# Second chunk's projections in the first iteration, query norms earlier, feed-forward begun in the last attention iterations

## The diff under test

In the first iteration the second chunk's K, Q and V products follow the first chunk's, so the second iteration has only its gate product; ScalarE's copies of them stand ahead of the casts of the next weight. The second chunk's rows are normed and turned at the start. Four of the memsets come later, at most four weight loads are in flight, and Wa arrives already in its tile's layout. The query norms are computed before the turn of the decays instead of at the end of the iteration. The quantised rows of feed-forward chunks 0 and 1 are made in attention iterations 31 to 33, the first hidden quarter is computed in iteration 32, and the bias vectors are loaded one iteration sooner. The last chunk's output is finished and stored in two halves.

```diff
 def load_p(n):
+            if n >= 4:
+                e.wait_ge(d_stg[(n - 4) % 16], 16 * ((n - 4) // 16 + 1))
...
 def pe(e):
+        e.wait_ge(s_xn, 2)
+        turn(PBT, XN, 8, s_tx)
...
-                turned(PA, WK, c, s_k)
+                if c != 1:
+                    turned(PA, WK, c, s_k)
...
+                if c == 0:
+                    e.wait_ge(s_xnt, 2)
+                    e.wait_ge(s_kt, 1)
+                    turned(PA, WK, 1, s_k)
...
+                    e.wait_ge(s_qt, 1)
+                    turned(PC, WQ, 1, s_q)
                     for p in range(2):
                         e.wait_ge(s_cast[p], 12)
+                    plain(PB, WV, 0, s_v)
+                    e.wait_ge(s_vb, 1)
+                    plain(PB, WV, 1, s_v)
...
+            if c == NCH:
+                e.wait_ge(s_xqb, 8)
+                e.wait_ge(s_e, 2 * a + 1)
+                turn(PAT, XN, 8, s_tx)
...
-                e.wait_ge(s_stg, c + 1)
+                e.wait_ge(s_qsq, c + 1)
                 e.wait_ge(s_cc, c + 1)
                 e.wait_ge(s_kn, c + 1)
+                for f in range(8):
+                    m = e.matmul(PT[:, 64 + 2 * f:66 + 2 * f], SQ[:, f * 128:(f + 1) * 128],
+                                 ONP[:], start=True, stop=True)
+                m.then_inc(s_pqn, 1)
+                e.wait_ge(s_stg, c + 1)
...
                 turn(PTT, STG, 2, s_tl)
...
-            if c < NCH:
-                e.wait_ge(s_qsq, c + 1)
-                e.wait_ge(s_lt, c + 1)
-                for f in range(8):
-                    m = e.matmul(PT[:, 64 + 2 * f:66 + 2 * f], SQ[:, f * 128:(f + 1) * 128],
-                                 ONP[:], start=True, stop=True)
-                m.then_inc(s_pqn, 1)
+            if c == NCH:
+                hidden(0, 0)
...
 def dve(e):
         front1(0)
         front2(0)
+        front1(1)
         rows(0)
+        front2(1)
+        e.memset(RD[:], 0.0).then_inc(s_init, 1)
+        rows(1)
...
+            if 1 <= c < NCH - 1:
+                rows(c + 1)
             weights(c, 1)
             if c == 0:
                 project(2)
                 project(3)
-            if c + 1 < NCH:
-                rows(c + 1)
...
+            if c == NCH - 1:
+                top(0)
-            if c == NCH + 1:
-                integers()
-                rows(NCH)
...
 def act(e):
         project(0)
...
+        for c in range(2):
+            e.wait_ge(s_k, c + 1)
+            e.copy(out=KT[c][:], in_=PA[:]).then_inc(s_kt, 1)
         project(1)
...
             if c == 0:
+                e.wait_ge(s_q, 2)
+                e.copy(out=QT[1][:], in_=PC[:]).then_inc(s_qt, 1)
                 project(2)
...
             weights(c, 3)
+            if c == NCH - 1:
+                centred(0)
             if c == 0:
+                e.wait_ge(s_v, 2)
+                e.copy(out=VB[1][:], in_=PB[:]).then_inc(s_vb, 1)
                 project(3)
```

More of the change, by code:

```diff
@@ L46, in build_program @@
     dWo = nc.dram_tensor("Wo", [E, E], F32, kind="ExternalInput").ap()
-    dWa = nc.dram_tensor("Wa", [E, H], F32, kind="ExternalInput").ap()
+    dWa = nc.dram_tensor("Wa", [128, 128], F32, kind="ExternalInput").ap()
     dAlog = nc.dram_tensor("A_log", [1, H], F32, kind="ExternalInput").ap()
@@ L159, in build_program @@
     XQI = sbB("XQI", [128, E], I8)
+    XQS = sbB("XQS", [128, E // 4], I32)
+    XQT = sbB("XQT", [128, E // 4], I32)
+    bcoln = ["xmx", "tx", "ru", "qx", "mxh", "ssh", "m2h", "sqm", "r2h", "t1", "rm2"]
+    BCOL = {n: sbB("b_" + n, [128, 1]) for n in bcoln}
     B1BC = sbB("B1BC", [128, FF])
@@ L165, in build_program @@
     HSS = [sbB("HSS%d" % i, [128, 4]) for i in range(2)]
-    bcoln = ["xmx", "tx", "ru", "qx", "mxh", "ssh", "m2h", "sqm", "r2h", "t1", "rm2"]
-    BCOL = {n: sbB("b_" + n, [128, 1]) for n in bcoln}
     QS2 = [sbB("QS2_%d" % i, [128, 1]) for i in range(2)]
@@ L334, in load_p, with blocks, store_x, load_xq @@
                 e.wait_ge(s_cast[i % 2], 4 * (k - 2) + i // 2 + 1)
+            if n >= 4:
+                e.wait_ge(d_stg[(n - 4) % 16], 16 * ((n - 4) // 16 + 1))
             dw = W4[k][0] if k < 4 else dWo
             e.dma_start(out=slot(n), in_=dw[i * 128:(i + 1) * 128, :]).then_inc(d_stg[n % 16], 16)
+        def blocks(scratch, r, w, j):
+            return scratch[r * C:(r + 1) * C, j * w:(j + 1) * w].rearrange("(g t) w -> t g w", g=4)
+        def store_x(c):
+            e.wait_ge(s_xq, c + 1)
+            e.dma_start(out=sXQ[c * C:(c + 1) * C, :], in_=XQI[:]).then_inc(d_xw, 16)
+        def load_xq(c):
+            e.wait_ge(d_xw, 16 * c)
+            if c >= 2:
+                e.wait_ge(s_xqt, c - 1)
+            for q in range(4):
+                e.dma_start(out=XQS8[32 * q:32 * q + 32, :].rearrange("t (g w) -> t g w", g=4),
+                            in_=blocks(sXQ, c, 256, q)).then_inc(d_xr, 16)
         load_x(0)
         e.dma_start(out=IDB[:], in_=dIdb).then_inc(d_idb, 16)
[L340 to L343, removed]
         load_x(1)
-        for n in range(16, 32):
+        for n in range(32):
             load_p(n)
@@ L357, in sp @@
                 e.dma_start(out=QZ[64:128, :, 128:256], in_=QT3[a % 2][64:128, :, :]).then_inc(d_qz, 16)
+            if c == NCH:
+                e.wait_ge(s_g, NCH)
+                e.dma_start(out=B1BC[:], in_=dB1.broadcast_to([128, FF])).then_inc(d_bias, 16)
+                e.dma_start(out=B2BC[:], in_=dB2.broadcast_to([128, E])).then_inc(d_bias, 16)
+            if c == NCH + 1:
+                store_x(1)
+                load_xq(1)
             if 1 <= c <= NCH:
@@ L431, in sp @@
                                 in_=blocks(sHQ, b, 1024, q)).then_inc(d_hr, 16)
-            if c + 1 < NCH:
-                e.wait_ge(s_xq, c + 2)
-                e.dma_start(out=sXQ[(c + 1) * C:(c + 2) * C, :], in_=XQI[:]).then_inc(d_xw, 16)
+            if 1 <= c < NCH - 1:
+                store_x(c + 1)
             if b >= 1:
@@ L438, in sp @@
                 load_xb(c + 2)
[L439 to L445, removed]
+            if 1 <= c < NCH - 1:
+                load_xq(c + 1)
             if b >= 0:
@@ L457, in sp @@
                                 in_=blocks(sATG, b, 256, q)).then_inc(d_ar, 16)
-        store_y(NCH - 1)
+        for h in range(2):
+            hf = slice(512 * h, 512 * h + 512)
+            e.wait_ge(s_yout, NCH + h)
+            e.dma_start(out=dy[T - C:T, hf], in_=YOUT[(NCH - 1) % 2][:, hf]).then_inc(d_y[(NCH - 1) % 2], 16)
         e.wait_ge(d_y[0], 16 * (NCH // 2))
-        e.wait_ge(d_y[1], 16 * (NCH // 2))
+        e.wait_ge(d_y[1], 16 * (NCH // 2 + 1))
     def pool(e):
-        e.dma_start(out=WST[0][:, 0:128].rearrange("p (k h) -> p k h", h=H),
-                    in_=dWa.rearrange("(k p) h -> p k h", p=128)).then_inc(d_wa, 16)
+        e.dma_start(out=WST[0][:, 0:128], in_=dWa).then_inc(d_wa, 16)
         e.wait_ge(s_init, 2)
@@ L470, in pool @@
             e.dma_start(out=dst, in_=src).then_inc(d_const, 16)
-        e.wait_ge(s_init, 16)
+        e.wait_ge(s_init, 12)
         for lo, base in ((48, 0), (112, -64)):
@@ L607, in spread, with hidden @@
             m.then_inc(s_pe, 1)
+        def hidden(c, pr):
+            n = 4 * c + pr
+            if n == 0:
+                e.wait_ge(s_xnt, NCH + 1)
+                e.wait_ge(s_wt, 32)
+            elif n == 1:
+                e.wait_ge(s_p, 2 * NCH)
+            else:
+                e.wait_ge(s_hb, n - 1)
+            for ns in range(2):
+                for kt in range(8):
+                    lo = kt * FF + pr * 1024 + ns * 512
+                    m = e.matmul(PH[pr % 2][:, ns * 512:(ns + 1) * 512], XNT[c % 2][:, kt, :],
+                                 W1Q[:, lo:lo + 512], start=(kt == 0), stop=(kt == 7))
+            m.then_inc(s_ph, 1)
         e.wait_ge(d_idb, 16)
@@ L618, in pe @@
                 e.wait_ge(s_xnt, c + 1)
-                if c:
+                if c >= 2:
                     e.wait_ge(s_gb, c)
-                turned(PA, WK, c, s_k)
+                if c != 1:
+                    turned(PA, WK, c, s_k)
                 if c == 0:
@@ L657, in pe @@
                         e.wait_ge(s_cast[p], 8)
-                elif o < 0:
-                    e.wait_ge(s_qt, c)
-                turned(PC, WQ, c, s_q)
+                if c != 1:
+                    turned(PC, WQ, c, s_q)
             if 0 <= a < NCH - 1:
@@ L665, in pe @@
                 else:
-                    e.wait_ge(s_vb, c)
+                    e.wait_ge(s_vb, 2)
                 turn(PBT, KT[a % 2], 8, s_tk)
@@ L670, in pe @@
                     e.wait_ge(s_kt, c + 1)
+                    if c == 1:
+                        e.wait_ge(s_gb, 1)
                 else:
@@ L692, in pe @@
                 if c == 0:
+                    e.wait_ge(s_qt, 1)
+                    turned(PC, WQ, 1, s_q)
                     for p in range(2):
                         e.wait_ge(s_cast[p], 12)
-                if o >= 0:
```

(102 more changed lines are left out.)

14 lines of the change are left out of this document (3 added, 11 removed).

## The computation

```python
xn = _layernorm(x)
# attention branch
q = l2norm(xn @ Wq); k = l2norm(xn @ Wk); v = xn @ Wv       # 16 heads of 64
alpha = exp(-exp(A_log) * softplus(xn @ Wa + dt_bias))
cum_log = cumsum(log(alpha + 1e-08))
l_mat = where(causal, exp(cum_log_i - cum_log_j), 0)
out = ((q @ k.T) * l_mat) @ v
out = out * rsqrt(mean(out * out) + 1e-06) * rms_w           # per head
attn = (out * silu(xn @ Wg)) @ Wo
# feed-forward branch
def bitlinear(x, w, b):
    return activation_quant(rmsnorm(x)) @ weight_quant(w).T + b
ffn = bitlinear(gelu(bitlinear(xn, w1, b1)), w2, b2)
return x + attn + ffn
```

## Baseline

| what | value |
|---|---|
| median of 3 runs | 1766.64 us |
| profiled execution, its own time | 1766.47 us |
| its span (slowest core, core 1) | 1764.9 us |
| TensorE busy | 1651.5 us (94%) |
| VectorE busy | 1305.2 us (74%) |
| ScalarE busy | 1110.5 us (63%) |
| GpSimd busy | 587.2 us (33%) |
| TensorE share of the chain that ended last | 83% |
| TensorE busy, 0 to 68 us | 19.7 us |
| TensorE busy, 712 to 770 us | 27.3 us |

### Profiler output for the unedited kernel

One profiled execution on the slowest core, in us unless ns is written; L12 is line 12 of the kernel. 1 busy time (PEld: TensorE's weight loads), 2 busy tenths in 40 slices (PEclk: granted clock), 3 DMA queues, 4 the chain that ended last, 5 costly groups with the idle time before them and its releaser, 6 DMA issues.

```text
span 1764.9 us, 40803 instructions; the slowest of 8 cores (1753.8 to 1764.9 us)
## 1 busy us (share of the span) xinstructions
PE 1651.5 (94%) x13108; PEld 950.1 (54%) x13108; DVE 1305.2 (74%) x2233; ACT 1110.5 (63%) x1589; POOL 587.2 (33%) x316
## 2 busy tenths in 40 slices
PE   2699999999999999579999999999999999999997
PEld 2477777777778777334444444444444444444443
DVE  5477678997767898577867778686777868777673
ACT  2456666666666666476766667666666766666662
POOL 4255655555565555312122221222212122221210
PEclk9799999999999999789999999999999999999999
DMA  9688666656666655633333333332333333333321
GB/s 301 197 227 232 174 176 170 163 157 174 169 174 176 167 159 161 203 96 106 128 95 115 102 122 113 102 126 93 123 102 117 116 100 117 99 125 106 105 86 62
DMA packets 175922, 248.68 MB, mean 141 GB/s; under 512 B 65888, under 2 KB 119040, under 8 KB 175584
## 3 DMA queue, kind: packets, MB, share of 16 engines
q1 hardware_dynamic: 175200, 245.73, 47.0%
q0 software_dynamic: 512, 0.35, 0.1%
HBM read 172.61 MB, written 64.88 MB: 135 GB/s over the span
## 4 chain that ended last, share of the span: by engine, by line
PE 83%; DVE 4%; issue 4%; SPq 4%; DMA 3%; ACT 2%; DVEq 0%; ACTq 0%
PE PY L777 24%; PE PH L768 24%; PE PYW L806 6%; PE PA L568 6%; PE PA L578 5%; PE PC L568 4%; PE PB L578 4%; SPq L336 3%; DMA W2Q<-Wg 1%; DMA scr_att<-GO 1%; PE PC L598 1%; PE PB L598 1%; PE PB L638 1%; PE PB L641 1%; PE PS L605 1%
## 5 line engine op out<-in xcount | busy, mean ns | idle before, releaser
L768 PE MATMUL PH<-W1Q,XNT 128*128 128x512 fp8e4 x2048 | 451.2, 381 | 13.4 <-DVE XNT L1120 12.0
L777 PE MATMUL PY<-W2Q,HQF 128*128 128x512 fp8e4 x2048 | 455.4, 381 | 5.0 <-DVE HQF L1105 5.0
L768 PEld LDWEIGHTS PH<-W1Q,XNT 128*128 128x128 bf16 x2048 | 201.2, 98 | 258.3 <-issue 19.5
L777 PEld LDWEIGHTS PY<-W2Q,HQF 128*128 128x128 bf16 x2048 | 201.1, 98 | 249.0 <-issue 9.3
L549 POOL TENSOR_TENSOR ATN<-ATBB,RR 128x1024 bf16<-128x1024 bf16 x32 | 60.8, 1901 | 558.5 <-DVE RR L1167 558.5
L1081 DVE SCALAR_TENSOR_TENSOR HG<-PH,A1ALL,B1BC 128x1024 f32<-128x1024 f32 x128 | 163.7, 1279 | 20.6 <-PE PH L768 20.0
L1423 ACT ACTIVATE HQI<-HG,QS 128x1024 int8<-128x1024 f32 x128 | 136.6, 1137 | 45.5 <-DVE QS L1176 45.5
L1088 DVE TENSOR_REDUCE HMX<-HG 128x1 f32<-128x1024 f32 x128 | 155.0, 1211 | 0.3 <-issue 0.3
L1414 ACT ACTIVATE DUMPB<-HG 128x1024 bf16<-128x1024 f32 x128 | 135.3, 1057 | 25.9 <-ACT HG L1408 24.8
L1408 ACT ACTIVATE HG<-HG 128x1024 f32<-128x1024 f32 x128 | 134.8, 1053 | 20.3 <-DVE HG L1081 19.7
L561 POOL TENSOR_TENSOR XB<-X,B2BC 128x1024 f32<-128x1024 f32 x32 | 75.3, 2354 | 214.6 <-DVE YOUT L1194 214.6
(11 more groups left out here) (186 smaller groups left out, 2697.1 us busy)
## 6 DMA issues: line engine op xcount, KB each, us to landing
X<-x SPq DMA_DIRECT2D x64, 512.0 KB, 4.9
WST<-w1t SPq DMA_DIRECT2D x64, 512.0 KB, 4.9
WST<-w2t SPq DMA_DIRECT2D x64, 512.0 KB, 4.1
scr_hq<-HQI SPq DMA_DIRECT2D x128, 128.0 KB, 1.8
HQS<-scr_hq SPq DMA_DIRECT2D x128, 128.0 KB, 3.0
y<-YOUT SPq DMA_DIRECT2D x32, 512.0 KB, 2.7
scr_g<-GO SPq DMA_DIRECT2D x32, 256.0 KB, 3.4
QZ<-QT SPq DMA_DIRECT2D x64, 128.0 KB, 6.0
```

The lines of the kernel that those rows point to most:

```text
L768: m = e.matmul(PH[pr % 2][:, ns * 512:(ns + 1) * 512], XNT[c % 2][:, kt, :], W1Q[:, lo:lo + 512], start=(kt == 0), stop=(kt == 7))
L777: m = e.matmul(PY[:, ns * 512:(ns + 1) * 512], HQF[:, kt, :], W2Q[:, kt * E + ns * 512: kt * E + (ns + 1) * 512], start=(kt == 0), stop=(k ...
```

## Expected

Both stages were taken as bound by TensorE, busy for 94% of the span, so only its waits could yield gains. Start 6, iterations 8, join 18 and end 1.5 sum to 33.5 us, giving 1733 us, range 1720 to 1749.

## Timing with the edit

The kernel needs nearly the same time, 0.35% less.

The kernel after takes 1759.57 us (median; before beside it 1765.6), a ratio of 0.9965 with a 95% interval of 0.9953 to 0.9977: 6.2 us faster by that ratio, and not 33. The ratio leaves out three slow executions (1959.66 us before, 1807.61 and 1823.52 us after, the latter two with one die at a lower granted clock), which the medians include.

The account below looks back on a forecast made before the run.

Parts of the forecast that it names:

- Start: Kernel start: second chunk's K, Q and V move from the second iteration into waits for weights; 6 of 10.8 us counted.
- strongest way to the other side: First gate projection at about 82 us, last exponentials and weights held up, join gains nothing: about 1770 us; slower 0.03.
- Within an iteration: Attention iterations: query norms no longer wait for transposed decays, 12.3 us in all; part returns as waits; 8 us counted.
- Join: Between the two stages: bias from about 733 us, second chunk's input ready early, first chunk's quantisation releases the loop; 18 us.
- End: Kernel end: last output in two halves and an earlier scale gain about 1.5 us.

## Afterwards

### Why the prediction was wrong

**The outcome in one sum.** The kernel is 6.2 us faster because one move gains 11.6 us and another loses about as much. The query norms, put ahead of the turn of the decays, alone bring the kernel before to 1754.58 us (ratio 0.9936). The second chunk's K, Q and V, put into the first iteration, cost 11.7 us: with them back in the second iteration the kernel after falls from 1759.57 to 1747.87 us (ratio 0.9900). By the medians of the cores the join of the two stages and the end gained 4.1 and 2.4 us, the other changes at the start 2.2 us, and the loop is 3.1 us longer than with the norms moved alone.

**Start: a gain of 6 us was counted, 7 us were lost.** The prediction credited 10.8 us for K, Q and V of the second chunk, products of 3.6 us each, and took off 4.8 us for two effects that it named: ScalarE copies the second chunk's product before it casts the next weight, and the emptied second iteration falls back on a chain of decays. Together they took back more than the whole credit; a late first gate product (about 82 us) stood only in its strongest way to the other side.

ScalarE ran its copies and casts in the order in which they are written, so each of three groups of casts waited for two products on TensorE, one behind the other, and no cast waited for its load; the last piece of the gate weight had landed 7 us before ScalarE began on it. The first gate product slid from 67.1 to 73.4 us. With the casts ahead of the copies and nothing else changed it starts at 65.5 us and the kernel takes 1747.99 us.

The credit itself was not there. From the first gate product to the third chunk's K the kernel after takes 24.9 us, against 25.4 before (medians of the cores): of 10.8 us, 0.5 came back. The row of that iteration before, and then after, from the view of stretches (window: length, then busy time of TensorE, its weight loads, VectorE, ScalarE, GpSimd; granted clock, DMA share, GB/s):

```profile
74.30:93.80 19.50, 18.70 (x237) 14.29 (x235) 11.22 (x29) 13.43 (x27) 10.80 (x7) 1.00 0.57 152
```

```profile
81.00:100.80 19.80, 12.20 (x91) 6.80 (x87) 15.35 (x28) 10.66 (x24) 11.18 (x7) 0.74 0.55 160
```

TensorE's busy time fell by 6.5 us and the stretch became no shorter. Before, the chain of waits through it is TensorE's own products, one behind the other; its last two pieces are these (start, duration, what):

```profile
84.48 3.48 PE PB L578 x16
...
89.06 3.47 PE PA L578 x16
```

After, the chain runs through small operations of VectorE, with ScalarE and short products between them, to the copy of the next rows for which half of the gate product waits:

```profile
83.52 2.02 DVE s_za L992
...
86.26 0.82 DVE s_sp L1006
...
96.84 0.69 DVE XNT L875
...
97.66 1.89 PE PA L587 x8
```

So TensorE was the limit of this iteration, as its busy share said, but a second chain lay close beneath it and took over: from VectorE's copy of one chunk's turned decays to that of the next chunk's it is 18.20 us before and 18.56 us after (20.1 on two of the eight cores). In the 18.56 us, four small operations of VectorE took 4.7 us more than before; each ran on until one of GpSimd ended (shown at the end). An estimate from these rows is that without them the iteration could have been up to 4.7 us shorter; no run tried it.

**Within an iteration: 8 us were counted, 8.5 were gained.** The wait for the transposed decays, 12.3 us in the trace before, is gone, and alone the move gains 11.6 us. The prediction expected a part to come back as waits for scores and decays. A part did come back in the whole change, but as 4.8 us of waits for the stored query norms, which the move alone does not show. So the move was worth 3 us more than counted and something else in the loop took 3 us back, most likely VectorE's new order, which was not tried alone; that 8 and 8.5 agree is in part luck.

**Join: 18 us were counted, 4 were gained.** The prediction let VectorE begin the first bias at 733 us, when the last weights are ternary, and let the first chunk's quantisation release the feed-forward loop. The bias began at 739.05 us on a core whose last gate product stood where it stood before (the first hidden quarter, which it needs, only started at 733.14), and the loop was released by the second chunk's bias. That the last exponentials could be held up stood in the prediction only in its strongest way to the other side. Three orders in queues stood in between:

- The bias vectors, 2.5 MB after broadcast, were loaded ahead of the last two weight pieces. A piece then took 11.95 us to land where the last one took 5.74, and ScalarE, waiting for it, made the last exponentials at 730.87 us instead of 724.66. The Trainium skill (DMA: Bandwidth & Descriptors, Queues, rings and completion order) says that a DMA engine takes the descriptors of one queue in ring order; by that a piece behind the broadcast waits for it, and the trace agrees (11.95 us; with the order turned round, a store behind the broadcast took 12.96 us).
- The quantised rows of the second chunk were stored and loaded ahead of the last attention output in the same queue. So the load of the first chunk's attention (750.43 us, before 741.05) came last before VectorE's sum of squares, which stands ahead of the scale in its order; VectorE stood idle for it for 0.96 us only, so this order alone is a small part as far as the rows show. With both orders turned back the output layer starts 66.0 us after the last gate product instead of 71.4, and the kernel takes 1755.35 us (ratio 0.9935).
- VectorE's bias of the second chunk stood behind the third chunk's maximum, whose input ScalarE makes only after four quantisations. TensorE waited 13.3 us there. With two bias quarters ahead of it the kernel takes 1756.82 us (ratio 0.9941). In the kernel before, that order lay in the shadow of the second chunk's late input, and its price could not be seen in the chain.

With these two edits and ScalarE's order together the kernel takes 1742.75 us (ratio 0.9860). The join then gains 15.5 us by the medians, near the 18 counted. The 1733 us of the prediction are still 10 us away: the second iteration's credit was never there, and the early output layer gives back some 4 us in waits of the first passes (from its start to the end 980.4 us, against 976.2 in the kernel after).

**End: 1.5 us were counted, 2.4 were gained** from the first output-layer product to the end. No run separated it; in the kernel with the norms moved alone, whose end is as before, the same stretch is 0.7 us shorter (977.9 us against 978.6), so some of the 2.4 is scatter.

### What to carry to other kernels

Before crediting work that is taken off a busy engine, add up the next chain beside it: here it was as long (18.6 us where the busy engine's had been 18.2), and the credit of 10.8 us came to 0.5. When work is moved forward, look in every in-order queue (ScalarE's, VectorE's, the DMA queue) at what now stands behind it. Removing a short wait that recurs on the engine which bounds a loop (11.6 of 12.3 us here) gained more than the start, the join and the end together as they were first ordered.

### What the hardware showed that was not expected

Small instructions of VectorE became long when they met GpSimd. In the second iteration of the kernel after, an operation on 128x16 elements took 2.01 us, and it ended when GpSimd's product did (81.90 + 3.60 us); another took 1.68 us and ended with a later one (94.98 + 1.90 us). The rows are from the timelines of VectorE and of GpSimd:

```profile
83.52 2.01 DVE L992 SCALAR_TENSOR_TENSOR s_za<-s_z 128x16 f32<-128x16 f32 x1
...
95.23 1.68 DVE L1068 TENSOR_TENSOR STG<-EC,STG 128x16 bf16<-128x16 f32 x1
```

```profile
81.90 3.60 POOL L536 TENSOR_TENSOR RD<-LT,SELB 48x2048 bf16<-48x2048 bf16 x1 [12.63 <-DVE LT L1088]
...
94.98 1.90 POOL L530 TENSOR_TENSOR VP<-VB,EW 128x1024 bf16<-128x1024 bf16 x1
```

Before, with the second chunk's own products between, the same two operations met none of GpSimd's:

```profile
79.93 0.18 DVE L954 SCALAR_TENSOR_TENSOR s_za<-s_z 128x16 f32<-128x16 f32 x1
...
89.42 0.17 DVE L1028 TENSOR_TENSOR STG<-EC,STG 128x16 bf16<-128x16 f32 x1
```

Two more operations grew in the same way, from 0.17 to 0.81 us and from 0.18 to 0.93 us. Together the four took 4.7 us more than before, on each of the eight cores. The Trainium skill (SBUF — State Buffer, Who interferes with whom) says that VectorE and GpSimd share one pair of SBUF ports under an exclusive lock; the trace agrees with it here (0.18 us without, 2.01 us with GpSimd at work).

The emptied iteration also lost clock. The granted clock over 81.0 to 100.8 us was 0.74, against 1.00 over the same iteration before. The first eight products of the gate, with waits of 2.75 and 1.81 us not long before, took 3.62 us, at the lower level (1.2 GHz, granted clock 0.50); the last eight took 1.89 us at the upper (2.4 GHz, granted clock 1.00). All sixteen took 3.62 us before, so TensorE's busy time fell by less than the products that were taken out.
